# Attention weights prepared two stages earlier, another order of the attention prologue, and the graph convolution's message on ScalarE

## The edit

- The attention's weight tiles become one object made at the start, in memory that the first stage's input tiles used. Its 38 loads are issued by SyncE in the experts' stage, behind the loads for experts 0 and 1 and ahead of those for expert 2; GpSimd clears the target and builds the masks there.
- The weights are turned at the start of the convolution (TensorE, with the copies on ScalarE), and the bound chain is spread over the convolution's first rounds.
- The convolution's bias is added on TensorE by a product of one row (`root_row`, the square root of the degree, which goes through DRAM once) and the bias. ScalarE then forms the message as relu(scale x result), and VectorE adds it to x as the last step of its round. VectorE guards the next batch ahead of the split of the batch before.
- ScalarE moves the aggregate of batch b - 1 after it has normalised batch b, and forms the message of batch b - 2 after that. The gathered rows get five buffers, used in turn.
- In the attention's prologue the jobs of batch 0 up to its queries, keys and values come first, with its residual between them, and the other three residuals after them. The constant rows of the stacked keys are written by ScalarE.

```diff
@@ run_experts: SyncE, after the loads for experts 0 and 1 @@
+            sp.wait_ge(aw.zeroed, 1)
+            for dst, src in aw.loads(t):
+                with nc.allow_non_contiguous_dma("small weights"):
+                    sp.dma_start(dst, src).then_inc(aw.w_in, 16)
...
@@ run_experts: GpSimd, first instruction @@
+            nc.gpsimd.memset(aw.whole[:], 0.0).then_inc(aw.zeroed, 1)
...
@@ run_experts: GpSimd, after dinv @@
+            nc.gpsimd.memset(aw.mask_qk[:], 0.0)
+            nc.gpsimd.tensor_copy(aw.ident_h[:], ident[:])
+            nc.gpsimd.memset(aw.mask_kq[:], 0.0).then_inc(aw.zeroed, 1)
+            pool.wait_ge(aw.zeroed, 2)
...
@@ gcn_layer: SyncE @@
-            sp.dma_start(bias[:], t["L1_gnn_b"].rearrange("(a n) -> a n", a=1).broadcast_to([P, D])).then_inc(w_in, 16)
+            sp.dma_start(bias[:], t["L1_gnn_b"].rearrange("(a n) -> a n", a=1)).then_inc(w_in, 16)
+            sp.wait_ge(turned_ready, 2)
+            sp.dma_start(root_flat[:], root_turned[:]).then_inc(w_in, 16)
+            sp.wait_ge(w_in, 48)
+            sp.dma_start(root_row[:], root_flat.rearrange("(a n) p -> a n p", a=1)).then_inc(w_in, 16)
...
@@ gcn_layer: GpSimd, in the loop over b @@
+                if b == 3:
+                    pool.wait_ge(aw.bound_ready, 3)
+                    nc.gpsimd.tensor_tensor(aw.qk_scale[:], aw.bound_all[:], neg_half[:, 0:2], ALU.pow)\
+                      .then_inc(aw.root_ready, 1)
...
@@ gcn_layer: ScalarE @@
+            def message(b):
+                act.wait_ge(out_pe, b + 1)
+                if b > 1:
+                    act.wait_ge(x3_ready, b - 1)
+                for it in range(T):
+                    n = b * T + it
+                    m = nc.scalar.activation(msg[:, b % 2, it, :], out_bank[b % 2][:, it * P:(it + 1) * P], ACT.Relu,
+                                             scale=dinv[:, n:n + 1])
+                m.then_inc(msg_ready, 1)
+
+            act.wait_ge(aw.w_pe, 1)
+            nc.scalar.activation(aw.turned[:, 0:4, :], turn_bank[0].rearrange("p (k c) -> p k c", c=P), ACT.Copy)
+            nc.scalar.activation(aw.turned[:, 4:8, :], turn_bank[1].rearrange("p (k c) -> p k c", c=P), ACT.Copy)
+            nc.scalar.activation(aw.turned[:, 8, :], turn_bank[2][:, 0:P], ACT.Copy)
+            nc.scalar.activation(aw.gate_w[:], turn_bank[2][:, AT_GATE:AT_FGATE].rearrange("p (e g) -> p e g", e=aw.NX), ACT.Copy)
+            nc.scalar.activation(aw.fgate_w[:], turn_bank[2][:, AT_FGATE:AT_FGATE + aw.NH], ACT.Copy).then_inc(aw.w_ready, 1)
+            act.wait_ge(turned_pe, 2)
             nc.scalar.activation(wT[:], w_bank[:, 0:D], ACT.Copy).then_inc(turned_ready, 1)
+            nc.scalar.activation(root_turned[:], root_bank[0:NT, 0:P], ACT.Copy).then_inc(turned_ready, 1)
             weigh(0)
             weigh(1)
             weigh(2)
             for b in range(B):
                 normalise(b)
+                if b > 0:
+                    move(b - 1)
+                if b > 1:
+                    message(b - 2)
                 if b + 3 < B:
                     weigh(b + 3)
-                move(b)
+            move(B - 1)
+            message(B - 2)
+            message(B - 1)
 
...
@@ gcn_layer: TensorE, start @@
+            pe.wait_ge(aw.w_in, aw.LOADS * 16)
+            for k in range(aw.NAT):
+                nc.tensor.transpose(turn_bank[k // 4][:, (k % 4) * P:(k % 4 + 1) * P], aw.nat[:, k, :], ident[:])
+            for e in range(aw.NX):
+                nc.tensor.transpose(turn_bank[2][:, AT_GATE + e * 16:AT_GATE + (e + 1) * 16], aw.nat_gate[:, e, :],
+                                    ident[0:16, 0:16])
+            nc.tensor.transpose(turn_bank[2][:, AT_FGATE:AT_FGATE + aw.NH], aw.nat_fgate, ident[0:aw.NH, 0:aw.NH])\
+              .then_inc(aw.w_pe, 1)
             pe.wait_ge(w_in, 32)
             nc.tensor.transpose(w_bank[:, 0:D], w[:], ident[:]).then_inc(turned_pe, 1)
+            pe.wait_ge(const_ready, 1)
+            nc.tensor.transpose(root_bank[0:NT, 0:P], root_deg[:], ident[:]).then_inc(turned_pe, 1)
...
@@ gcn_layer: TensorE, project @@
-                    m = nc.tensor.matmul(block_out, hT[:, b % 2, it * P:(it + 1) * P], wT[:], start=True, stop=True)
+                    nc.tensor.matmul(block_out, hT[:, b % 2, it * P:(it + 1) * P], wT[:], start=True, stop=False)
+                    m = nc.tensor.matmul(block_out, root_row[:, b * T + it, :], bias[:], start=False, stop=True)
...
+            nc.tensor.matmul(turn_bank[0][0:1, :], aw.sx_bound[:], w_sq[:, 0:aw.NX, :], start=True, stop=True)
+            nc.tensor.matmul(turn_bank[1][0:1, 0:P], aw.sx_bound[:], w_sq[:, aw.NX, :], start=True, stop=True)\
+              .then_inc(aw.bound_pe, 1)
+            pe.wait_ge(aw.bound_ready, 2)
+            nc.tensor.matmul(turn_bank[2][:, 0:2], ones[0:1, :], aw.bound[:], start=True, stop=True).then_inc(aw.bound_pe, 1)
             for b in range(B):
                 aggregate(b)
+                if b == 0:
+                    pe.wait_ge(w_in, 64)
                 project(b)
...
@@ gcn_layer: VectorE @@
-            def message(b):
-                dve.wait_ge(out_pe, b + 1)
-                for it in range(T):
-                    n = b * T + it
-                    m = nc.vector.scalar_tensor_tensor(out=msg[:, b % 2, it, :], in0=out_bank[b % 2][:, it * P:(it + 1) * P],
-                                                       scalar=dinv[:, n:n + 1], in1=bias[:], op0=ALU.mult, op1=ALU.add)
-                m.then_inc(msg_ready, 1)
-
             def update(b):
                 dve.wait_ge(msg_ready, b + 1)
                 xb = x_all[:, tiles(b), :]
-                nc.vector.scalar_tensor_tensor(out=xb, in0=msg[:, b % 2], scalar=0.0, in1=xb, op0=ALU.max, op1=ALU.add)\
-                  .then_inc(x3_ready, 1)
-
+                nc.vector.tensor_tensor(xb, xb, msg[:, b % 2], ALU.add).then_inc(x3_ready, 1)
+
+            def bounds(step):
...
+                if step == 5:
+                    dve.wait_ge(aw.root_ready, 1)
+                    chain.link(nc.vector.tensor_scalar(aw.qk_scale[:], aw.qk_scale[:], aw.REACH, None, ALU.mult))
+                    nc.vector.tensor_scalar(aw.turned[:, 0:aw.NX, :], aw.turned[:, 0:aw.NX, :], aw.qk_scale[:, 0:1], None,
+                                            ALU.mult)
+                    nc.vector.tensor_scalar(aw.turned[:, aw.NX, :], aw.turned[:, aw.NX, :], aw.qk_scale[:, 1:2], None, ALU.mult)
+                    chain.link(nc.vector.tensor_tensor(aw.exp_scale[:], aw.qk_scale[:, 0:1], aw.qk_scale[:, 1:2], ALU.mult))
+                    chain.link(nc.vector.reciprocal(aw.exp_scale[:], aw.exp_scale[:]))
+                    nc.vector.tensor_scalar(aw.exp_scale[:], aw.exp_scale[:], float(aw.HD) ** 0.5, None, ALU.mult)
+
...
+            bounds(0)
             guard(0)
...
-                if i >= 3:
-                    update(i - 3)
                 if i < B:
                     dve.wait_ge(cleaned, i + 1)
                     nc.vector.copy_predicated(y_ok[:, s], finite[:, s], y_w[:, s]).then_inc(merged, 1)
-                if 2 <= i < B + 2:
-                    message(i - 2)
                 if i < B:
                     dve.wait_ge(merged, i + 1)
                     nc.vector.tensor_tensor(xb, xb, y_ok[:, s], ALU.add).then_inc(x2_ready, 1)
+                if i + 1 < B:
+                    guard(i + 1)
                 if 1 <= i <= B:
                     low(i - 1)
-                if i + 1 < B:
-                    guard(i + 1)
                 if i < B:
                     dve.wait_ge(x2_ready, i + 1)
                     for it in range(T):
@@ -1247,6 +1431,9 @@
                     chain.link(m)
                     n = tiles(i)
                     nc.vector.tensor_scalar(mv[:, n, 1], mv[:, n, 1], 1e-5, None, ALU.add).then_inc(var_ready, 1)
+                if i >= 3:
+                    update(i - 3)
...
@@ attention_layer: order of the prologue, on every engine @@
-        handle(("norm_x",), -NH, None, 0)
-        handle(("scale_x",), -NH, None, 0)
-        for r in range(NH):
+        early = [job for job in PRE_JOBS if job[0] not in ("max", "max_split", "neg")]
+        for job in early:
+            handle(job, 0, side_use.use() if job[0] in SIDE_JOBS else None, 0)
+            if job == ("scale_x",):
+                handle(("norm_x",), 1 - NH, None, 0)
+            if job == ("xT", 1):
+                handle(("resid",), -NH, side_use.use(), 0)
+            if job == ("sx",):
+                handle(("scale_x",), 1 - NH, None, 0)
+        for r in range(1, NH):
...
-        turn(PRE_JOBS, -1, 1)
+        turn([job for job in PRE_JOBS if job not in early], -1, 1)
...
@@ attention_layer: ScalarE, start @@
-            act.wait_ge(w_in, LOADS * 16)
+            nc.scalar.activation(k1[SPAN:SPAN + 2].rearrange("p a n s -> p (a n s)"),
+                                 ones[SPAN:SPAN + 2, 0:1].broadcast_to([2, 2 * NH * N]), ACT.Copy, scale=HUGE)\
```

(119 more changed lines are left out.)

181 lines of the change are left out of this document (43 added, 138 removed).

## The program it belongs to

```python
# experts: h is layernorm(x), each token goes to one expert e with share prb
hmid = relu(einsum('ecd,edf->ecf', buf, w1) + b1[:, None, :])
ybuf = einsum('ecf,efd->ecd', hmid, w2) + b2[:, None, :]
y = nan_to_num(ybuf[idx, pos_g] * (prb * kept)[:, None], nan=0.0, posinf=1e4, neginf=-1e4)
...
# graph convolution: X is layernorm(x)
adj_hat = adj + eye(N)
d = sum(adj_hat, -1) ** (-0.5)
H = matmul(d[..., :, None] * adj_hat * d[..., None, :], X)
x = x + relu(einsum('bnf,of->bno', H, W) + b)
...
# attention: x is layernorm(x)
sx = einsum('bsh,ndh->bnsd', x, hl_w) + hl_b[None, :, None, :]
q = einsum('bnsd,neod->bneso', sx, wq)
k = einsum('bnsd,nod->bnso', sx, wk)
v = einsum('bnsd,nod->bnso', sx, wv)
scores = einsum('bnesd,bntd->bnest', q, k) * d ** 0.5 + causal
att = softmax(scores, axis=-1)
...
resid = sx[arange(nh), arange(nh)]   # batch n's head n, for the first four batches
hn = layernorm(mixed + resid, ln_g, ln_b)
```

## The kernel as it stood

| measure | value |
|---|---|
| median of three runs | 2597.17 us (2596.46 to 2605.58) |
| the profiled execution's own time | 2600.16 us |
| its span | 2598.5 us |
| TensorE matmul busy | 2147.6 us, 83% of the span |
| VectorE busy | 1680.9 us, 65% |
| ScalarE busy | 1134.9 us, 44% |
| GpSimd busy | 733.5 us, 28% |
| mean granted TensorE clock, share of full speed | 0.888 |

### Profiler output for the unedited kernel

How to read it: one execution, slowest core, us unless ns; L and a number is a source line. 1 busy time by engine, 2 the same in 40 slices (tenths; PEclk the granted TensorE clock), 3 DMA queues, 4 the chain that set the end, 5 groups by cost and what they waited for, 6 DMA issues and landing times.

```text
span 2598.5 us, 45724 instructions
## 1 busy us (share of the span) xinstructions
PE 2147.6 (83%) x14135; PEld 1370.1 (53%) x14135; DVE 1680.9 (65%) x4008; ACT 1134.9 (44%) x2534; POOL 733.5 (28%) x638
## 2 busy tenths in 40 slices
PE   5998998998995539935349999999999999999993
PEld 3777777777775527723224444444444444444441
DVE  3787787877877611057435776777777776777762
ACT  3454454454452214434213554545555554545441
POOL 0222222222223650067200132323232232323233
PEclk8999999999997569967658899999999999999986
DMA  3222222212212132111011110111111110111100
GB/s 111 64 75 73 64 74 73 73 65 73 73 45 82 39 110 83 59 45 30 9 31 32 32 36 14 28 36 36 32 36 36 37 31 14 34 36 36 32 6 8
DMA packets 86128, 123.49 MB, mean 48 GB/s; under 512 B 22997, under 2 KB 47705, under 8 KB 85977
## 3 DMA queue, kind: packets, MB, share of 16 engines
q1 hardware_dynamic: 77656, 107.32, 14.6%
q0 software_dynamic: 5248, 13.64, 1.7%
q10 hardware_dynamic: 3072, 0.53, 0.1%
HBM read 70.32 MB, written 19.14 MB: 34 GB/s over the span
## 4 chain that ended last, share of the span: by engine, by line
PE 35%; issue 5%; DVE 5%; POOL 2%; ACT 1%; ACTq 1%; SPq 1%; DMA 0%; POOLq 0%; DVEq 0%
PE banks L1815 6%; PE banks L1819 5%; PE banks L1798 4%; PE banks L1857 4%; DVE a_top L2006 3%; PE banks L1842 2%; PE banks L1880 2%; PE banks L1885 2%; PE banks L1801 2%; PE banks L1874 1%; ACTq L1734 1%; PE banks L1859 1%; ACT a_prob L1700 1%; PE banks L1899 1%; SPq L1600 1%
## 5 line engine op out<-in xcount | busy, mean ns | idle before, releaser
L1700 ACT ACTIVATE a_prob<-banks,exp_scale 128x512 f32<-128x512 f32 x640 | 429.4, 686 | 457.7 <-PE banks L1798 306.6
L2006 DVE TENSOR_REDUCE a_top<-banks 128x1 f32<-128x384 f32 (+3 forms) x704 | 416.2, 636 | 188.7 <-PE banks L1859 184.0
L439 PEld LDWEIGHTS banks<-value,weight 128*128 128x128 f32 x4096 | 493.0, 200 | 57.4 <-issue 48.9
L439 PE MATMUL banks<-value,weight 128*128 (+1 forms) x4096 | 503.3, 284 | 17.4 <-DVE weight L539 15.4
L539 DVE SCALAR_TENSOR_TENSOR weight<-q_row,k_steep,adjT 128x512 f32<-128x512 f32 x512 | 448.1, 935 | 14.0 <-issue 8.1
L262 POOL TENSOR_TENSOR acc<-acc,head_share 128x512 f32<-128x512 f32 x128 | 187.1, 1462 | 518.5 <-ACT head_share L321 515.7
L1857 PE MATMUL banks<-k,q 96*128 96x512 f16 (+3 forms) x1024 | 256.9, 308 | 24.9 <-DMA k<-k_lo 17.3
L1798 PE MATMUL banks<-q,k 98*128 98x512 f16 x640 | 250.1, 393 | 26.8 <-ACT a_prob L1700 13.6
L321 ACT ACTIVATE head_share<-banks,rden 128x128 f32<-128x128 f32 x512 | 145.1, 365 | 203.2 <-DVE rden L550 203.2
L1815 PE MATMUL banks<-a_prob,a_v 128*32 128x512 f32 x1280 | 188.6, 664 | 22.8 <-ACT a_prob L1700 22.5
L1668 POOL TENSOR_TENSOR r<-s,neg_half 128x16 f32<-128x16 f32 x32 | 93.0, 2905 | 369.8 <-DVE s L1958 369.8
(11 more groups left out here) (306 smaller groups left out, 3293.2 us busy)
## 6 DMA issues: line engine op xcount, KB each, us to landing
q_row<-q_spread SPq DMA_DIRECT2D x128, 256.0 KB, 3.5
adj_in<-in_adj_dram SPq DMA_DIRECT2D x16, 1024.0 KB, 5.8
q<-q_hi SPq DMA_DIRECT2D x128, 128.0 KB, 2.4
q<-q_lo SPq DMA_DIRECT2D x64, 128.0 KB, 2.4
expert_in<-zero SPq DMA_DIRECT2D x8, 640.0 KB, 6.3
rows<-expert_in SPq DMA_DIRECT2D x8, 640.0 KB, 3.9
expert_out<-y POOLq DMA_DIRECT2D x8, 640.0 KB, 3.2
x_all<-in_x_dram SPq DMA_DIRECT2D x16, 256.0 KB, 2.9
```

Of the source, the lines that this page charges most:

```text
L439: m = nc.tensor.matmul(bank_o[h % 2][:, it // 2, it % 2, :], weight[:, h % 2, jt, it * P:(it + 1) * P], value[:, b % 2, jt, h, :], start=( ...
L1700: nc.scalar.activation(prob[:, prob_slot(par, g), n, :], score_bank(g, n), ACT.Exp, scale=exp_scale[:, 0:1]).then_inc(prob_ready, 1)
L2006: nc.vector.tensor_reduce(top[:, sc, n, experts[0]:experts[-1] + 1], ps[:, 0:width].rearrange("p (e k) -> p e k", e=len(experts)), AX, ALU ...
```

## Forecast, written ahead of the run

The attention's start was taken as bound by a chain, not a busy engine. Attention 52 plus convolution rounds 12, minus tail 3 and experts 2, made 59 us less: 2538 us expected, between 2522 and 2560.

## Timing with the edit

The edit saved 1.3% of the run time.

The changed kernel took 2566.19 us as the median of four runs (2558.98 to 2573.77), against 2597.2 us before; the ratio is 0.9874 (95% interval 0.9837 to 0.9911), 31 us less where 59 us less were forecast. The profiled execution, with a span of 2572.2 us, is the slowest of the four.

A forecast was written before the change was run, and what follows sets the result against it.

The forecast's parts named there:

- The weights and the order of the attention's start: Attention's start: 36.1 us of loading, turning and scaling weights leave; three residuals fit the 17.3 us stacking wait; 52 us less.
- The convolution's rounds: Convolution: GpSimd idles only 0.68 us a round; twelve gather rounds gain at most 0.6 each, last four some 1.2; 12 us.
- The mechanism apart from that: Convolution: the guard, 1.2 us between split and statistics, leaves the path closing the round; moving the message gives little by itself.
- The tail: Convolution's end: gives back some 3 us, since the last aggregation now stands behind the projection before it.
- The experts: Experts' stage: of the 38 loads 2 us may show, as expert 2's rows queue behind them.
- The way to a slower kernel: Convolution, move behind the next normalisation: rounds some 5 us longer, 80 us in 16, ending at 2627 us; slower 0.02.
- ring of split, projection and aggregation: Convolution: with the move behind the next normalisation these three wait on one another in a circle, each round some 5 us longer.

## Review

### Why the prediction was wrong

The main cause of the measured outcome: the attention's start became 52.5 us shorter, as forecast, and the convolution 18.2 us longer, because the bias, now added by one-row products on TensorE in turn with the 128-row projections, lengthened each projection from 1.16 to 3.39 us, begin to end at the high clock level, and made TensorE the engine that sets the stage. With the products left out the convolution fell from 178.8 to 155.5 us; with the four bias products of a batch behind its four projections instead of in turn with them, to 155.0 us. Against the forecast the convolution is 27 us off (9 us shorter forecast, 18.2 us longer measured) and the experts 3.6 us (2 us longer forecast, 5.6 us measured).

- **The weights and the order of the attention's start: right.** The forecast took the 36 us of loading, turning and scaling out of the stage and hid three of the four residuals behind the stacking transfers, 52 us together. Measured were 52.5 us. The three residuals ended 4.4 us before the stacked keys were there.
- **The convolution's rounds: wrong, the step that failed.** The forecast took GpSimd's idle 0.68 us in a round, one batch's share of the stage, as the limit and so 12 us of gain. It had no term for the bias products, though the diff doubles the number of the projection's passes. Their two prices are the passes themselves (to the next aggregation a batch's 16 passes take 2.17 us when the bias products stand together, the eight without bias 1.00 us) and the changes between 128-row and one-row operands, 0.19 us each, eight in a batch instead of two. The 15 rounds from the first to the last of GpSimd's 16 powers got 5.3 us longer (132.05 against 126.8 us), and what TensorE had not done by the last power fell into the tail behind it.
- **The mechanism apart from that: right, its size a little high and partly luck.** With the bias products grouped and the 38 small loads behind the last expert's, the 15 rounds took 117.5 us, 9.3 us less than before, where 12 us were forecast; the part up to the first power took 0.5 us more, and the tail 15.1 instead of 12.4 us, which is the forecast 3 us. The convolution came out 6 us shorter, against 9 in the forecast. That the rounds came so near is partly luck. One round's 0.68 us was not the whole idle time: GpSimd's waits for the statistics fell by 18 us (from 31.7 us in 15 waits to 13.7 us in 3), while its own work in the rounds grew from 79.9 to 88.3 us, for which the forecast had no term and of which no run shows the reason.
- **The tail: wrong by 9 us.** It was forecast to take 3 us more, and it took 12 more (24.35 against 12.4 us): most of three aggregations and three projections, one behind the other on TensorE, after the last power.
- **The experts: right mechanism, too small.** The forecast put 2 us on expert 2's rows queueing behind 38 small loads; it was 5.6 us in this profile and 1.2 to 5.7 us over the five with the loads there, and it was gone with the loads behind those of the last expert (165.6 us, 165.7 before the change).
- **The way to a slower kernel: half seen.** The forecast's ring of split, projection and aggregation, 5 us a round, did not form: from the second batch on TensorE no longer waited for the split but for ScalarE's move alone, 13.7 us in 16 waits. But it was the right place to look; what it lacked was the engine's own work. VectorE's wait of 56 us for the message, its largest in the convolution after the change, was a consequence: with VectorE's update of x one round later some 72 us of waits stood at other instructions as before, and the stage took 179.1 us.

### What to carry to other kernels

Moving an addition to an engine with idle time is priced by what it adds to that engine's own sequence, not by its idle share: here eight changes between 128-row and one-row operands a batch, with the passes, used up what TensorE had free, and grouping like operands gave 24 us back. Where one wait in a profile grows large, ask which engine has stopped waiting; that one, not the waiter, sets the pace. Small transfers put ahead of a needed one on a queue can delay it: here 38 of them took 20.8 us to issue, and the load behind them came 14 us later than without them, so they belong behind the last that is needed soon.

### What the runs showed of the hardware that was not expected

A change between 128-row and one-row operands cost 0.19 us at the high clock level, more than the 0.11 us of a pass among its like: 16 passes took 2.17 us with two changes in them, 2.95 us with six and 3.33 us with eight. Between a projection and an aggregation, both of 128 rows, the aggregation's operand was loaded 0.12 us ahead of its first pass; behind a one-row product that load began with the pass. The Trainium skill, "TensorEngine Tiling (Array Packing)", section "Key Properties", says that changing the tiling mode drains TensorE. The measured price fits such a drain; whether the hardware takes a one-row operand as another mode, no run here shows.
